# A recommendation tower on one core: the calls of all four tiles written out in a new order

### Which function is being tuned?

```python
e = jnp.stack([tbl_k[ids[:, k]] for k in range(26)], axis=1)        # 512 x 26 x 64
x = layer_norm(dense_t @ Wd.T, gd, bd)                              # 512 x 128
y = layer_norm(jnp.einsum('bnd,ed->bne', e, Ws), gs, bs)
y = jnp.einsum('bne,pn->bep', y, Wsi)                               # 26 rows mixed to 32 tokens
y = jnp.swapaxes(layer_norm(y, gsi, bsi), 1, 2)
T = jnp.concatenate([x[:, None, :], y], axis=1)                     # 33 tokens
Z = jnp.einsum('bnd,bmd->bnm', T, T)[:, TRIL_I, TRIL_J]             # 528 pair products
z = layer_norm(Z @ Wl.T, gl, bl) * mask                             # 384 of 512 columns in use
h = jnp.concatenate([z, dense_t], axis=1)
h = jnp.maximum(h @ W_top1 + b_top1, 0.0)
h = jnp.maximum(h @ W_top2 + b_top2, 0.0)
out = h @ W_top3                                                    # 512 x 1
```

### Which lines change?

No operation and no buffer is new. `step` goes from PE, ACT and DVE, and each engine has one written list for all four tiles; waits that stood between the steps move into the first call that needs them. `extra_weights`, `pair_sums`, `dense_token`, `scale_top`, `scale_pairs`, `add_bias` and `copy_last_weights` stand earlier, the head of tile 0 starts in tile 1, and the heads of tiles 1 and 2 have moved to earlier chunks. The diff, cut to the start and the end of the lists:

```diff
             def mix_tables(t, m):
                 pe.wait_ge(rows_scaled, n(t, m))
+                if (t, m) == (0, 1):
+                    pe.wait_ge(proj_ready, 2)
...
@@ TensorE
-            step(0, 1)
-            top_bias()
-            pe.wait_ge(proj_ready, 2)
-            step(0, 2)
-            turn_bias()
-            step(0, 3)
-            extra_weights([0, 1])
-            step(1, 0)
-            extra_weights([2, 3])
-            step(1, 1)
...
+            quad_rows(0, 0)
+            top_bias()
+            transpose_rows(0, 1)
+            mix_tables(0, 0)
+            quad_rows(0, 1)
+            turn_bias()
+            widen(0, 0)
+            extra_weights([0])
+            transpose_rows(0, 2)
+            extra_weights([1])
+            extra_weights([2])
+            quad_rows(0, 2)
+            mix_tables(0, 1)
+            extra_weights([3])
+            mix_tables(0, 2)
...
             transpose_rows(3, 2)
-            mix_tables(3, 1)
+            turn_features(2)
             quad_rows(3, 2)
             token_products(3, 0)
+            interact(2, [0])
             widen(3, 1)
-            top2(1)
+            mix_tables(3, 2)
+            interact(2, [1])
             transpose_rows(3, 3)
-            top3(1)
-            mix_tables(3, 2)
+            interact(2, [2])
             quad_rows(3, 3)
-            turn_features(2)
             token_products(3, 1)
             widen(3, 2)
+            interact(2, [3])
             mix_tables(3, 3)
-            interact(2, [0])
+            top1(2, [0, 1])
             widen_last()
-            interact(2, [1, 2])
+            feature_variance(2)
             token_products(3, 2)
-            interact(2, [3])
+            top1(2, [2, 3])
             token_products(3, 3)
-            top1(2, [0, 1, 2, 3])
-            feature_variance(2)
+            top2(2)
             turn_last_features()
+            top3(2)
             last_interact(0)
...
+            last_variance(0)
+            last_variance(1)
+            last_variance(2)
             last_top1(0, [0, 1])
-            last_variance(0)
+            last_variance(3)
             last_top1(0, [2, 3])
             last_top1(1)
-            last_variance(1)
-            last_variance(2)
-            last_variance(3)
             last_top1(2)
             last_top2_bias()
-            top2(2)
             last_top2(0)
             last_top2(1)
-            top3(2)
             top3(3)
@@ ScalarE
             square(3, 2)
-            mix_move_last()
-            token_root(3, 2)
-            put_dense_token(3, 2)
-            square(3, 3, [0])
-            put_dense_token(3, 3)
-            square(3, 3, [1])
-            gram_move(3, 1)
-            token_root(3, 3)
-            gram_move(3, 2)
             interactions_out(2)
             square_interactions(2)
+            token_root(3, 2)
+            mix_move_last()
+            square(3, 3)
+            feature_root(2)
+            gram_move(3, 2)
+            token_root(3, 3)
+            relu1(2)
             gram_move(3, 3)
-            feature_root(2)
+            relu2(2)
             last_features_out()
+            outputs(2)
...
-            relu1(2)
             last_relu1(0)
             last_relu1(1)
-            relu2(2)
             last_relu2()
-            outputs(2)
@@ VectorE
             token_variance(3, 2)
+            sum_squares(2)
             invert_token_deviation(3, 2)
-            make_tokens(3, 2, [0])
+            make_tokens(3, 2)
             token_variance(3, 3)
-            make_tokens(3, 2, [1])
+            invert_deviation(2)
             invert_token_deviation(3, 3)
+            scale_first_layer(2)
             make_tokens(3, 3)
-            sum_squares(2)
+            first_layer(2)
             features(3)
             pair_features(3)
             last_features_out()
-            invert_deviation(2)
             last_interactions_out(1)
             last_interactions_out(2)
             last_interactions_out(3)
-            scale_first_layer(2)
-            first_layer(2)
+            last_invert_deviation()
             last_scale_share(0)
             last_scale_share(1)
-            last_invert_deviation()
             last_first_layer(0)
```

More of the change, by code:

```diff
@@ L223, in dlrm_tower @@
         block = ctx.enter_context(nc.Block())
[L233 to L237, removed]
         def n(t, m=0):
@@ L428, in token_products @@
                 pe.wait_ge(x_put, n(t, m))
+                if (t, m) == (0, 0):
+                    pe.wait_ge(dense_out, 3)
                 free_after(pe, gram_out, n(t, m) - 1)
@@ L441, in turn_features @@
                     pe.wait_ge(wf_ready, 1)
+                    pe.wait_ge(x_ready, TILES)
                 if to is p_a:
@@ L473, in top1 @@
                 pe.wait_ge(zc_out, t + 1)
+                if t == 0:
+                    pe.wait_ge(top_ready, 3)
                 for h in blocks:
@@ L483, in top2 @@
                 pe.wait_ge(h1_out, t + 1)
+                if t == 0:
+                    pe.wait_ge(w2_in, 32)
                 for o in blocks:
@@ L555, in top3 @@
                 mm.then_inc(out_done, 1)
[L557 to L574, removed]
             dense_share(0)
@@ L581, in _ @@
             dense_share(1)
-            step(0, 0)
+            dense_share(2)
+            transpose_rows(0, 0)
             dense_share(3)
-            pe.wait_ge(dense_out, 2)
-            step(0, 1)
+            quad_rows(0, 0)
             top_bias()
-            pe.wait_ge(proj_ready, 2)
-            step(0, 2)
+            transpose_rows(0, 1)
+            mix_tables(0, 0)
+            quad_rows(0, 1)
             turn_bias()
-            step(0, 3)
-            extra_weights([0, 1])
-            step(1, 0)
@@ L593, in _ @@
-            extra_weights([2, 3])
-            step(1, 1)
[L595 to L599, removed]
+            widen(0, 0)
[7 more added lines that the diff above has]
+            mix_tables(0, 2)
+            transpose_rows(0, 3)
@@ new lines, in _ @@
+            widen(0, 1)
+            token_products(0, 0)
+            quad_rows(0, 3)
+            token_products(0, 1)
+            widen(0, 2)
+            mix_tables(0, 3)
+            transpose_rows(1, 0)
+            quad_rows(1, 0)
+            token_products(0, 2)
+            widen(0, 3)
+            mix_tables(1, 0)
+            transpose_rows(1, 1)
+            quad_rows(1, 1)
+            token_products(0, 3)
+            widen(1, 0)
+            mix_tables(1, 1)
+            transpose_rows(1, 2)
@@ L600, in _ @@
+            turn_features(0)
+            quad_rows(1, 2)
+            token_products(1, 0)
+            interact(0, [0])
+            widen(1, 1)
+            interact(0, [1])
+            mix_tables(1, 2)
+            transpose_rows(1, 3)
+            interact(0, [2])
+            quad_rows(1, 3)
+            token_products(1, 1)
+            widen(1, 2)
+            interact(0, [3])
+            mix_tables(1, 3)
+            top1(0, [0, 1, 2, 3])
             transpose_rows(2, 0)
-            mix_tables(1, 3)
@@ L602, in _ @@
-            token_products(1, 1)
-            interact(0, [1])
+            feature_variance(0)
+            token_products(1, 2)
+            widen(1, 3)
             quad_rows(2, 0)
-            widen(1, 3)
-            token_products(1, 2)
-            interact(0, [2])
+            top2(0)
+            mix_tables(2, 0)
             transpose_rows(2, 1)
-            interact(0, [3])
-            quad_rows(2, 1)
-            mix_tables(2, 0)
+            top3(0)
             token_products(1, 3)
@@ L613, in _ @@
             widen(2, 0)
-            feature_variance(0)
-            top1(0, [0, 1])
+            quad_rows(2, 1)
+            turn_features(1)
+            transpose_rows(2, 2)
+            interact(1, [0])
             mix_tables(2, 1)
-            transpose_rows(2, 2)
-            top1(0, [2, 3])
             quad_rows(2, 2)
@@ L621, in _ @@
             widen(2, 1)
+            interact(1, [1])
+            mix_tables(2, 2)
+            interact(1, [2])
             transpose_rows(2, 3)
-            mix_tables(2, 2)
+            interact(1, [3])
             quad_rows(2, 3)
-            top2(0)
             token_products(2, 1)
-            top3(0)
             widen(2, 2)
-            turn_features(1)
+            top1(1, [0, 1])
+            feature_variance(1)
             mix_tables(2, 3)
+            top1(1, [2, 3])
             transpose_rows(3, 0)
-            interact(1, [0])
             token_products(2, 2)
+            quad_rows(3, 0)
             widen(2, 3)
-            quad_rows(3, 0)
-            interact(1, [1, 2, 3])
+            top2(1)
+            mix_tables(3, 0)
+            top3(1)
             transpose_rows(3, 1)
             quad_rows(3, 1)
-            mix_tables(3, 0)
             token_products(2, 3)
-            feature_variance(1)
             widen(3, 0)
-            top1(1, [0, 1, 2, 3])
+            mix_tables(3, 1)
```

(309 more changed lines are left out.)

### Where does the old version spend its time?

The page is one execution under the profiler, slowest core; times in us unless marked ns, Lnnn a source line. Parts: engine busy times, 40 slices in busy tenths (PEclk is TensorE's granted clock), DMA queues, the critical chain, the costliest instruction groups (busy, mean ns, idle before and its releaser), DMA issues.

```text
span 173.6 us, 4665 instructions
## 1 busy us (share of the span) xinstructions
PE 146.9 (85%) x1868; PEld 116.9 (67%) x1868; DVE 116.1 (67%) x228; ACT 96.4 (56%) x217; POOL 101.3 (58%) x109
## 2 busy tenths in 40 slices
PE   0799859879589976682999999979899999998994
PEld 1444355559185754652989978769788777878992
DVE  1289897666837888946069989646789866663450
ACT  3024127666538588783549578674766778432141
POOL 3777777777777777777777777777777100000000
PEclk9999987997969999996599999999999999999999
DMA  5993811111111111111111111111111000000000
GB/s 124 330 376 58 301 29 30 25 34 23 30 28 32 27 29 24 26 30 23 33 27 30 29 28 29 24 26 34 23 30 26 15 4 0 6 6 0 0 4 0
DMA packets 5276, 8.48 MB, mean 49 GB/s; under 512 B 1891, under 2 KB 2277, under 8 KB 5126
## 3 DMA queue, kind: packets, MB, share of 16 engines
q0 software_dynamic: 3328, 3.41, 10.3%
q1 hardware_dynamic: 1926, 4.76, 8.2%
HBM read 8.17 MB, written 0.00 MB: 47 GB/s over the span
## 4 chain that ended last, share of the span: by engine, by line
POOL 57%; issue 19%; PE 17%; DMA 2%; DVE 2%; ACT 1%; POOLq 1%; DVEq 0%; ACTq 0%
POOL rows L310 57%; PE p_a L459 2%; PE p_q L527 2%; PE p_mix L396 2%; DMA rows<-in_table,idx 1%; PE p_y L512 1%; PE p_b L486 1%; PE p_rt L545 1%; DMA ids_sb<-in_ids 1%; PE p_g L432 1%; DVE zb L1170 1%; POOLq L69 1%; PE p_a L554 1%; PE p_y L409 1%; PE p_a L461 1%
## 5 line engine op out<-in xcount | busy, mean ns | idle before, releaser
L310 POOL DMA_INDIRECT rows<-in_table,idx x104 | 100.7, 968 | 31.7 <-issue 31.4
L1147 DVE TENSOR_REDUCE y_var<-sq 128x16 f32<-128x512 f32 x32 | 20.6, 678 | 8.9 <-ACT sq L749 8.6
L396 PE MATMUL p_mix<-proj,rows 128*128 128x192 f32 (+4 forms) x128 | 24.2, 341 | 0.0
L396 PEld LDWEIGHTS p_mix<-proj,rows 128*128 128x128 f32 x128 | 22.5, 220 | 0.7 <-DVE rows L1140 0.6
L378 PE MATMUL p_rt<-setup_a_sb,rows 128*128 128x128 f32 x52 | 9.9, 308 | 14.2 <-DMA rows<-in_table,idx 14.2
L409 PE MATMUL p_y<-mix,ws_g 64*128 64x256 f32 x120 | 19.5, 413 | 1.8 <-ACT p_y L720 1.6
L749 ACT ACTIVATE sq<-p_y 128x512 f32<-128x512 f32 x30 | 16.5, 591 | 6.4 <-PE p_y L409 6.4
L1161 DVE TENSOR_TENSOR tok<-p_y,y_inv 128x512 f32<-128x512 f32 x30 | 19.6, 685 | 0.4
L378 PEld LDWEIGHTS p_rt<-setup_a_sb,rows 128*128 128x128 f32 x52 | 6.2, 154 | 20.1 <-issue 19.4
L720 ACT ACTIVATE p_y<-seed 128x512 f32<-128x512 f32 x30 | 17.4, 599 | 2.0 <-DVE tok L1161 1.9
L387 PE MATMUL p_q<-quad,rows_t 128*128 128x128 f32 x104 | 15.9, 295 | 0.6 <-ACT rows_t L701 0.6
(11 more groups left out here) (171 smaller groups left out, 224.5 us busy)
## 6 DMA issues: line engine op xcount, KB each, us to landing
rows<-in_table,idx POOLq DMA_INDIRECT x104
w<-in_w_top SPq DMA_DIRECT2D x5, 256.0 KB, 4.2
wp<-in_w_pairs SPq DMA_DIRECT2D x1, 1024.0 KB, 8.7
dn<-in_dense SPq DMA_DIRECT2D x1, 512.0 KB, 4.7
w_d<-in_w_top_dense SPq DMA_DIRECT2D x1, 512.0 KB, 7.5
setup_b_sb<-in_setup_b SPq DMA_DIRECT2D x1, 479.0 KB, 7.9
setup_a_sb<-in_setup_a SPq DMA_DIRECT2D x1, 439.0 KB, 6.7
first_sb<-in_first SPq DMA_DIRECT2D x1, 145.0 KB, 2.6
```

The lines of the kernel that those rows point to most:

```text
L310: pool.indirect_dma_start(out=rows[:, g, half, :], out_offset=None, in_=table, in_offset=bass.IndirectOffsetOnAxis(ap=idx[:, t, c:c + 1], ...
L396: mm = pe.matmul(p_mix[:, lo:hi], rows[:, g, :, :].rearrange("p h d -> p (h d)"), proj[:, g, j0:j1, :], start=(i == 0), stop=(i == len(NEE ...
L1147: dve.tensor_reduce(y_var[:, half * EX:(half + 1) * EX], sq[:, half * COLS:(half + 1) * COLS].rearrange("p (b q) -> p b q", q=PROJ), AX.X, ...
```

### How fast was the old version?

| | |
|---|---|
| median of 3 executions | 176.59 us (175.39 to 176.62) |
| profiled execution: its own time, its span | 175.36 us, 173.6 us |
| busy: PE, DVE, ACT, POOL | 146.9, 116.1, 96.4, 101.3 us |
| chain that ended last | POOL 57%, issue 19%, PE 17%, DMA 2%, DVE 2% |
| gathers (L310) | 104, 968 ns each, 31.4 us of idle time before them put down to "issue" |

### What happened to the run time?

Faster: a run takes 0.83% less time than it did.

The changed kernel takes 175.07 us (median of 20 executions) where the kernel before takes 176.26 us (20): ratio 0.9917, 95% interval 0.9891 to 0.9942. The intervals do not meet, so how much faster is not known closer than 1.2 to 2.7 us by the medians; the forecast of 174.1 us (2.5 us less) lies between them.

What follows compares the result with a forecast made beforehand. Two bounds: POOL's back-to-back gathers until 134.4 us, unchanged, then a 36.8 us tail with PE busy 33.2 us. Moving top2(2) and top3(2) saves 1.98 + 0.54 = 2.5 us: 176.6 - 2.5 = 174.1 us, range 171.8 to 176.6 us.

Steps and rivals of the forecast that it cites:

- 2.5 us off the end: Final chain: tile 2's top2 (1.98 us) and top3 (0.54 us) run while PE waits for the last features, saving 2.5 us.
- The change leaves the gathers as they are: POOL's 104 gathers, issued back to back until 134.4 us without waiting for another engine, stay as they are.
- The middle cancels, within half a microsecond: Start of tail: unloaded PE against new DVE and ACT order; last feature transpose stays within half a microsecond of 153.48 us.
- The way to "slower": Crowded setup delays mix_tables(0, 1) before tile 1's first gather; 4 us spare, 4 us beyond gives about 178 us; chance 0.09.

Runs made afterwards that it cites:

- the second profile of the changed kernel: Profile of a 174.36 us execution of the changed kernel, unaltered, when it was run again beside the follow-up experiments.
- second set: The changed kernel run again unaltered beside the experiments: 173.7 us (4 executions) against 176.35 us (13) for the kernel before, ratio 0.9809.
- first set: The first measurement of the changed kernel: 175.07 us (20 executions) against 176.26 us (20) for the kernel before, ratio 0.9917.

### Why was the prediction right on the direction and near on the size, and where its steps were off?

The main cause of the gain is the one that was named: tile 2's second and third top layers no longer stand between the last tile's own layers, but run while TensorE would wait for the last features. With only these two put back and TensorE's clock held up in the tail by idle matmuls (matmuls in its pauses whose results nobody reads), the kernel took 176.87 us, ratio 0.9971 to the kernel before; with the new place and idle matmuls 174.0 us, ratio 0.9852. At the same mean granted clock of 0.99, executions took 174.78 and 175.11 us with the old place, 173.03 and 173.13 us with the new one. The traces show the same amount in one place: 6.08 us against 4.07 us from the last tile's first layer to the end.

**"2.5 us off the end" was mis-sized; it measured 2.0 us.** The sum took away all of 1.98 + 0.54 us, the time of the two layers. Behind the first layer a round trip over VectorE and ScalarE (0.44 + 0.42 us and the gaps) must be made before the next layer can start. It used to pass unseen beside the bias product (0.64 us) and tile 2's layer (1.98 us), 2.62 us together; without the latter it shows, and 0.93 us pass there. So that step gives 1.7 us, and the third layer and small shifts the rest.

**"The change leaves the gathers as they are" was wrong in both profiles of the changed kernel.** No gather waits for another engine, as forecast, but the last one went out at 135.48 and 135.66 us, against 134.41 us before: their work took 978 and 979 ns each instead of 968 ns. Most of the delay, 0.9 and 1.0 us, was there when tile 1's first gather went out (37.82 and 37.94 us against 36.91 us). One gather stretched to 2.31 us beside a setup operation of VectorE (1.96 us) that the new order puts there; before the change the same operation ran 9 us later and stretched a gather to 1.56 us. With that operation 12 us later than in the changed kernel, the gather of 2.31 us took 0.95 us and another took 1.56 us. The Trainium skill, "GPSIMD Engine Reference", section "Key points", says that GpSimd shares its SBUF interfaces with VectorE and that instructions with two SBUF inputs contend; that operation has two, and the trace agrees by these numbers. Whether all of the 1.1 to 1.25 us comes from such overlaps is not shown, and the new order alone does not fix it: with idle matmuls, which leave the setup as it is, the last gather went out at 134.68 us, and with the two layers put back as well at 134.43 us.

**"The middle cancels, within half a microsecond" missed by the absolute time, and counted from the last gather it held on one profile and not on the other.** The last feature transpose, forecast to stay at 153.48 us, started at 155.18 and 154.11 us in the two profiles. From the last gather to the last tile's interactions it was 22.92 us before and 22.65 us in the second profile of the changed kernel; in the first it was 24.33 us. There TensorE ran at half clock from 130.6 to 134 us as well as at 154.6 to 158 us, the second only from 152.5 to 156 us. TensorE was busy all through the stretch from 130.6 us, so half of its 3.4 us is an estimate of what it cost: 1.7 us, the size of the difference between the two profiles. The order on VectorE, which puts tile 2's head ahead of the last tokens, was not what cost time: with the last tokens made first they came 1.0 us earlier, TensorE then waited 2.20 us for tile 2's activations, and the kernel took 175.31 us, no less than the changed one.

**The way to "slower" was real, but it lay further off.** The mixing step that the first gather of tile 1 waits for ended at 35.6 us instead of 32.9 us, 2.2 us ahead of that gather. In the kernel with the setup operation moved back it ended at 38.1 us and the gather did wait, 1.46 us where 0.30 us is usual.

What the forecast had not seen is the clock. With the two layers put back and no idle matmuls the kernel took 179.35 us (ratio 1.012), 2.5 us more than with them: behind a pause of TensorE of 2.04 us the granted clock fell to half, another pause of 2.87 us ahead of the last features followed, and the clock stayed at half for about 10 us, so that eight matmuls of the final chain took 2.04 us instead of 1.13 us. In the changed kernel a pause of 2.03 us brought half clock too, but for about 3.5 us only, with the moved layer in place of the second pause. So the moved work also bridges a pause. The Trainium skill, "TensorE: Matmul & The Clock Gate", section "Part 1: The HAM clock gate", says that an idle TensorE is put at 1.2 instead of 2.4 GHz; the granted clock of 0.50 behind these pauses agrees. Not every pause had this end: with the last tokens made first TensorE paused for 2.20 us and the granted clock stayed at 1.00. In the changed kernel itself idle matmuls held the clock at full through the tail and no gain was measured (174.0 us beside 173.7 us).

What stays open is the size of the gain: two sets of the same kernel gave ratios of 0.9917 and 0.9809, on either side of the 1% that the forecast gave a chance of 0.63 to be passed. That the second set's 2.65 us comes near the 2.5 us of the forecast is in part luck, as its profile has 2.0 us from the end and 1.25 us lost before the last gather. Within the first set the time went with the granted clock: the four executions with a mean of 0.979 or more took 173.2 to 174.1 us, the nine with 0.961 or less 174.5 to 178.5 us. But the second set took 173.3 to 174.4 us at 0.960 to 0.979, so the mean clock does not account for the difference between the sets, and no run shows what does.

### What carries over to other kernels?

Work of an earlier tile that stands in the last tile's dependent chain is worth moving into a pause ahead of it; take off its duration less the round trip that it used to hide. Before calling a stream untouched, look at what the new order puts beside it on an engine that may share its path to memory. And ask what else keeps TensorE busy in the pause that is left: here a pause of 2.87 us was left, and the final chain behind it started at half clock.

### What was not expected of the hardware?

A gather's issue on GpSimd, 0.94 us nearly always, took 2.31, 2.12 and 1.85 us in three profiles beside a VectorE operation of 128x1728 with two SBUF inputs, and 1.56 to 1.60 us in the other five. Moving 2.5 us of matmuls out of a pause and back into the final chain cost 5.7 us, of which idle matmuls in the pauses gave 2.5 us back. Two pauses of TensorE of about the same length, 2.03 and 2.20 us in two kernels, ended differently: behind the first the granted clock fell to half, behind the second it stayed at 1.00.
